# An adaLN block with attention and routed experts: the condition is flipped ahead of its silu, and batch 0's set-up is rearranged

## The edit

Six things, named a to f below:

- a: `cond` is loaded by ACT's queue instead of SP's. PE flips it as it comes; exp, 1 + exp, reciprocal and product then run on 128 partitions of 16 elements, and the product writes `silu_t` itself. The copy of L887 and its semaphores go.
- b: SP issues x of batch 0 first, then the modulation weights, then x of batch 1.
- c: for batch 0 ACT normalises tiles 0 and 1 only, DVE tiles 2 and 3, behind the statistics of batch 1; PE flips each tile as it is ready.
- d: the column products go to `mixed[0]` instead of `side[1]`, so that the flips no longer wait for DVE's copies.
- e: the two gate products move behind the flips of batch 0.
- f: batch 0's gate row is no longer read back from memory: PE spreads it by a product with a column of `ident` (16 partitions to 128), ACT copies it out of PSUM behind `query`, and `values` of batch 0 waits for that copy.

```diff
@@ sync
-            sp.dma_start(cond[:], c_in).then_inc(cond_loaded, 16)
+            load_x(batch_at(0))
             sp.dma_start(wmod_sb[:], wmod).then_inc(s_small2, 16)
-            for n in range(2):
-                load_x(batch_at(n))
+            load_x(batch_at(1))
...
             def load_gate1(b):
-                if not real(b):
+                if not real(b) or b.n == 0:
                     return
@@ tensor
-            pe.wait_ge(s_silu, 1)
+            pe.wait_ge(cond_loaded, 16)
             pe.wait_ge(s_consts, 1)
-            nc.tensor.transpose(side[0][:, 0:B], silu[:], ident[0:B, 0:B]).then_inc(s_silu_tp, 1)
+            nc.tensor.transpose(side[0][:, 0:B], cond[:], ident[0:B, 0:B]).then_inc(cond_flipped, 1)
             pe.wait_ge(s_silu_t, 1)
             pe.wait_ge(s_small2, 16)
             for n, part in enumerate((0, 1, 3, 4)):
-                last = nc.tensor.matmul(side[1][:, n * B:(n + 1) * B], wmod_sb[:, part * H:(part + 1) * H],
+                last = nc.tensor.matmul(mixed[0][:, n * B:(n + 1) * B], wmod_sb[:, part * H:(part + 1) * H],
                                         silu_t[:], start=True, stop=True)
             last.then_inc(s_cols, 1)
...
-                pe.wait_ge(xn_ready, b.n + 1)
-
-                if b.n == 0:
-                    pe.wait_ge(s_dve0, 6)
+                wait(pe, xn_ready, b.n)
                 wait(pe, v_ready, b.n)
                 for j in range(J):
+                    if b.n == 0:
+                        pe.wait_ge((xn0_act, xn0_dve)[j // 2], j % 2 + 1)
                     last = nc.tensor.transpose(side[1][:, j * P:(j + 1) * P], xn[:, j, :], ident[:])
                 last.then_inc(xn_flipped, 1)
+                if b.n == 0:
+                    gate_products()
...
             def flip_v(b):
+                if b.n == 0:
+                    pe.wait_ge(s_mod, 1)
+                    nc.tensor.matmul(flipped[1][:, 0:H], ident[0:B, 0:1].to_broadcast([B, P]), gate_rows[:, 0:H],
+                                     start=True, stop=True).then_inc(gate0_spread, 1)
@@ scalar
-            act.wait_ge(cond_loaded, 16)
-            nc.scalar.activation(cond_e[:], cond[:], ACT.Exp, scale=-1.0).then_inc(s_cond_e, 1)
+            act.dma_start(cond[:], c_in).then_inc(cond_loaded, 16)
+            act.wait_ge(cond_flipped, 1)
+            nc.scalar.activation(cond_e[:], side[0][:, 0:B], ACT.Exp, scale=-1.0).then_inc(s_cond_e, 1)
...
-                for j in range(J):
+                for j in range(J // 2 if b.n == 0 else J):
                     last = nc.scalar.activation(xn[:, j, :], x_tile[:, b.x, j, :], ACT.Identity,
                                                 bias=offset1[:, b.p, j:j + 1], scale=rstd1[:, b.p, j:j + 1])
-                last.then_inc(xn_ready, 1)
+                    if b.n == 0:
+                        last.then_inc(xn0_act, 1)
+                if b.n > 0:
+                    last.then_inc(xn_ready, 1)
...
+                if b.n == 0:
+                    act.wait_ge(gate0_spread, 1)
+                    nc.scalar.activation(gate1[:, 0, :], flipped[1][:, 0:H], ACT.Copy).then_inc(gate0_kept, 1)
@@ vector
-            nc.vector.tensor_tensor(silu[:], cond[:], cond_s[:], ALU.mult).then_inc(s_silu, 1)
+            nc.vector.tensor_tensor(silu_t[:], side[0][:, 0:B], cond_s[:], ALU.mult).then_inc(s_silu_t, 1)
             ln1(batch_at(0))
             variance1(batch_at(0))
-            dve.wait_ge(s_silu_tp, 1)
-            nc.vector.tensor_copy(silu_t[:], side[0][:, 0:B]).then_inc(s_silu_t, 1)
             ln1(batch_at(1))
+            dve.wait_ge(offset1_ready, 1)
+            for j in range(J // 2, J):
+                nc.vector.tensor_scalar(xn[:, j, :], x_tile[:, 0, j, :], rstd1[:, 0, j:j + 1], offset1[:, 0, j:j + 1],
+                                        ALU.mult, ALU.add).then_inc(xn0_dve, 1)
             variance1(batch_at(1))
...
-                dve.wait_ge(gate1_loaded[b.p], 16 * (b.h + 1))
+                if b.n == 0:
+                    dve.wait_ge(gate0_kept, 1)
+                else:
+                    dve.wait_ge(gate1_loaded[b.p], 16 * (b.h + b.p))
```

More of the change, by code:

```diff
@@ L93, in adaln_block @@
         cond = sb("cond", [B, H])
[L94 to L97, removed]
+        cond_e = sb("cond_e", [P, B])
+        cond_d = sb("cond_d", [P, B])
+        cond_s = sb("cond_s", [P, B])
         silu_t = sb("silu_t", [P, B])
@@ L215, in adaln_block @@
         s_cond_e = sem("s_cond_e")
-        s_silu = sem("s_silu")
-        s_silu_tp = sem("s_silu_tp")
+        cond_flipped = sem("cond_flipped")
+        gate0_spread = sem("gate0_spread")
+        gate0_kept = sem("gate0_kept")
         s_silu_t = sem("s_silu_t")
@@ L236, in adaln_block @@
         xn_ready = sem("xn_ready")
+        xn0_act = sem("xn0_act")
+        xn0_dve = sem("xn0_dve")
         xn_flipped = sem("xn_flipped")
@@ L462, in flip_xn, with gate_products @@
                     return
-                pe.wait_ge(xn_ready, b.n + 1)
-                if b.n == 0:
-                    pe.wait_ge(s_dve0, 6)
+                wait(pe, xn_ready, b.n)
                 wait(pe, v_ready, b.n)
                 for j in range(J):
+                    if b.n == 0:
+                        pe.wait_ge((xn0_act, xn0_dve)[j // 2], j % 2 + 1)
                     last = nc.tensor.transpose(side[1][:, j * P:(j + 1) * P], xn[:, j, :], ident[:])
                 last.then_inc(xn_flipped, 1)
+                if b.n == 0:
+                    gate_products()
+            def gate_products():
+                for n, part in enumerate((2, 5)):
+                    last = nc.tensor.matmul(mixed[1][0:B, n * H:(n + 1) * H], silu_t[:],
+                                            wmod_sb[:, part * H:(part + 1) * H], start=True, stop=True)
+                last.then_inc(s_rowsp, 1)
             def project(b):
@@ L882, in _ @@
             dve.wait_ge(s_dve0, 2)
-            nc.vector.tensor_tensor(silu[:], cond[:], cond_s[:], ALU.mult).then_inc(s_silu, 1)
+            nc.vector.tensor_tensor(silu_t[:], side[0][:, 0:B], cond_s[:], ALU.mult).then_inc(s_silu_t, 1)
             ln1(batch_at(0))
             variance1(batch_at(0))
-            dve.wait_ge(s_silu_tp, 1)
-            nc.vector.tensor_copy(silu_t[:], side[0][:, 0:B]).then_inc(s_silu_t, 1)
             ln1(batch_at(1))
+            dve.wait_ge(offset1_ready, 1)
+            for j in range(J // 2, J):
+                nc.vector.tensor_scalar(xn[:, j, :], x_tile[:, 0, j, :], rstd1[:, 0, j:j + 1], offset1[:, 0, j:j + 1],
+                                        ALU.mult, ALU.add).then_inc(xn0_dve, 1)
             variance1(batch_at(1))
             dve.wait_ge(s_cols, 1)
[L892 to L895, removed]
+            nc.vector.tensor_copy(shift1[:], mixed[0][:, 0:B]).then_inc(s_dve0, 1)
+            nc.vector.tensor_scalar_add(scale1[:], mixed[0][:, B:2 * B], 1.0).then_inc(s_dve0, 1)
+            nc.vector.tensor_copy(shift2[:], mixed[0][:, 2 * B:3 * B]).then_inc(s_dve0, 1)
+            nc.vector.tensor_scalar_add(scale2[:], mixed[0][:, 3 * B:4 * B], 1.0).then_inc(s_dve0, 1)
             dve.wait_ge(s_rowsp, 1)
```

## What the kernel has to compute

```python
x = L0_attn_inputs                                        # [16, 512, 128]
mod = (silu(L0_c) @ L0_wmod).reshape(16, 6, 1, 128)       # L0_c: [16, 128], the condition
sa, ca, ga, sb, cb, gb = (mod[:, n] for n in range(6))
ga = (2 * (ga >= 0) - 1) * maximum(abs(ga), 0.25)         # gb likewise
h = layernorm(x) * (1 + ca) + sa
x = x + ga * attention(h)       # Q = K = V = h @ Wq + bq, softmax over 512 keys
h = layernorm(x) * (1 + cb) + sb
x = x + gb * experts(h)         # sigmoid router, one of 8 experts for each token, gelu
```

## The kernel as it stood

| | |
|---|---|
| median of 3 runs | 354.4 us (354.29 to 354.92) |
| profiled execution | 354.34 us |
| its span, first to last instruction | 352.6 us |
| PE, DVE, ACT, POOL busy, share of the span | 92%, 79%, 63%, 55% |

### One profiled run, no edit

One profiled execution on the slowest core, in us unless ns is written; L12 is line 12 of the kernel. 1 busy time (PEld: TensorE's weight loads), 2 busy tenths in 40 slices (PEclk: granted clock), 3 DMA queues, 4 the chain that ended last, 5 costly groups with the idle time before them and its releaser, 6 DMA issues.

```text
span 352.6 us, 8419 instructions
## 1 busy us (share of the span) xinstructions
PE 325.0 (92%) x2578; PEld 299.6 (85%) x2578; DVE 278.9 (79%) x1114; ACT 223.5 (63%) x477; POOL 193.1 (55%) x224
## 2 busy tenths in 40 slices
PE   2799999999999999999989898899999999999960
PEld 2388788889888988898878798899999999999960
DVE  5378898898889888988997896899897777877730
ACT  2589987888788878887866585654445454434320
POOL 5016467545754575457525445877566556565661
PEclk9999999999999999999999999999999999999995
DMA  3394124337653666943536612664989554454300
GB/s 113 116 256 104 44 68 131 100 112 121 146 105 104 123 128 188 249 138 111 105 91 224 231 50 87 186 205 134 289 259 307 166 171 120 127 139 125 93 21 4
DMA packets 34493, 49.27 MB, mean 140 GB/s; under 512 B 4320, under 2 KB 26115, under 8 KB 34448
## 3 DMA queue, kind: packets, MB, share of 16 engines
q1 hardware_dynamic: 27504, 31.74, 37.0%
q0 software_dynamic: 6368, 16.92, 12.9%
q10 hardware_dynamic: 576, 0.07, 0.1%
HBM read 28.21 MB, written 20.96 MB: 139 GB/s over the span
## 4 chain that ended last, share of the span: by engine, by line
PE 70%; DVE 13%; ACT 6%; issue 5%; DVEq 2%; DMA 1%; POOL 1%; POOLq 0%; SPq 0%; ACTq 0%
PE mixed L625 14%; PE mixed L525 12%; PE flipped L512 6%; PE side L479 4%; PE scores L502 3%; PE scores L500 3%; PE scores L501 3%; PE side L545 3%; PE side L469 2%; PE scores L609 2%; PE scores L610 2%; PE scores L608 2%; PE side L537 2%; PE side L487 2%; PE flipped L609 2%
## 5 line engine op out<-in xcount | busy, mean ns | idle before, releaser
L1406 POOL DMA_INDIRECT sorted_rows<-payload,slots x64 | 63.9, 998 | 79.8 <-DVE slots L1044 64.9
L1433 POOL DMA_INDIRECT out_dram<-y_out,tokens x71 | 74.9, 1055 | 42.4 <-DVE y_out L1105 25.8
L625 PE MATMUL mixed<-down_slot,hidden 128*128 128x128 f32 x568 | 70.1, 276 | 2.5 <-ACT hidden L804 2.5
L625 PEld LDWEIGHTS mixed<-down_slot,hidden 128*128 128x128 f32 x568 | 66.5, 192 | 3.0 <-ACT hidden L804 3.0
L525 PE MATMUL mixed<-v_sb,probs_t 128*128 128x128 f32 x512 | 69.0, 278 | 0.0
L747 ACT ACTIVATE probs<-scores,row_max 128x512 f32<-128x512 f32 x64 | 44.0, 687 | 35.1 <-DVE row_max L937 33.4
L525 PEld LDWEIGHTS mixed<-v_sb,probs_t 128*128 128x128 f32 x512 | 62.2, 192 | 0.2
L937 DVE TENSOR_REDUCE row_max<-scores 128x1 f32<-128x512 f32 x64 | 44.1, 688 | 19.0 <-PE scores L502 19.0
L789 ACT ACTIVATE f_hi<-side 128x256 fp32r<-128x256 f32 (+1 forms) x39 | 14.3, 366 | 42.8 <-PE side L587 42.8
L512 PE MATMUL flipped<-ident,probs 128*128 128x128 f32 x256 | 39.1, 275 | 0.4 <-ACT probs L747 0.3
L755 ACT ACTIVATE probs_t<-flipped 128x512 f32<-128x512 f32 x64 | 37.9, 594 | 0.0
(11 more groups left out here) (187 smaller groups left out, 768.7 us busy)
## 6 DMA issues: line engine op xcount, KB each, us to landing
rows<-sorted_rows SPq DMA_DIRECT2D x32, 388.0 KB, 3.7
x_tile<-in_L_attn_inputs_dram SPq DMA_DIRECT2D x16, 256.0 KB, 3.2
payload<-stored_gates SPq DMA_DIRECT2D x16, 256.0 KB, 9.3
sorted_rows<-pad_rows SPq DMA_DIRECT2D x9, 388.0 KB, 4.6
w_parts<-in_L_ffn_W_dram SPq DMA_DIRECT2D x1, 2048.0 KB, 8.8
rows<-sorted_rows SPq DMA_DIRECT2D x7, 194.0 KB, 2.6
out_dram<-y_out,tokens POOLq DMA_INDIRECT x71
gate<-stored_gates SPq DMA_DIRECT2D x16, 64.0 KB, 5.8
```

The costliest lines, as they stand in the source:

```text
L625: last = nc.tensor.matmul(mixed[t % 2][:, u * H:(u + 1) * H], hidden[:, t % 2, f, u * P:(u + 1) * P], down_slot[:, t % 3, f, :], start=(f ...
L1406: nc.gpsimd.indirect_dma_start(rows_dram, bass.IndirectOffsetOnAxis(ap=slots[:, c:c + 1], axis=0), payload[:, b.q, j, :], None).then_inc(s ...
L1433: nc.gpsimd.indirect_dma_start(out_rows, bass.IndirectOffsetOnAxis(ap=tokens[:, t % RING, u:u + 1], axis=0), y_out[:, t % RING, u, :], Non ...
```

## Expected

PE's own work was taken to bound the kernel from 15.22 us on, behind a single set-up thread through all engines. 354.34 - 1.77 (set-up) - 0.8 (clock) = 351.8 us, range 351.0 to 353.4.

## Measured

New time over old: 0.993, so faster.

| | before | after |
|---|---|---|
| median | 354.54 us (354.11 to 354.92, 6 runs) | 352.22 us (351.40 to 352.93, 6 runs) |
| ratio | | 0.993, 95% interval 0.9914 to 0.9945 |
| profiled execution, its span | 354.34, 352.6 | 352.24, 350.5 |

What follows compares the result with a forecast made beforehand.

Steps and rivals of the forecast that it cites:

- The sum up to the query's end: Batch 0's set-up: 0.82 + 0.82 + 0.23 - 0.1 = 1.77 us earlier, query's end at 13.3 instead of 15.07.
- the 3.1 that was the bound: Condition's load on ACT's queue: another tiny load there took 3.1 us, which would mean landing at 3.9.
- The clock's step: PE from the query's end to the score products: upper clock level from about 12 us, worth 0.8, bounds 0 and 1.25.
- Gapless from the flips to the projection's end: PE in the set-up: no gap from 8.1 to 12.0, 3.9 us, so the upper clock level was expected from about 12.
- the later rise: Rival on PE's clock: rise only from the query on (352.6) or as before at 18.4 (353.2); chance 0.28.
- the prediction's own sign of being wrong: PE's first score products: costing 0.43 each, instead of the expected 0.23, would show the forecast wrong.
- that rival: The later clock rise on PE: lead stays 1.77, 352.6, or 353.2 with the rise at 18.4; chance 0.28.
- Carried to the end: Loop behind 18 us: PE's own work in nearly all slices, so the whole lead was carried to the end.
- a late condition: Rival on the condition's load: landing at 3.9 gives back 1.0, 352.8 with early rise, 353.6 without; chance 0.13.
- a slower kernel: Rival on DVE's wait for the condition: landing from about 5.5 on makes the kernel slower, 355.2; chance 0.04.

Runs made afterwards that it cites:

- e5: Changed kernel with batch 0's statistics and variance ahead of the condition's three steps on DVE; 351.56 us, ratio 0.9916 to the kernel before.
- e8: Changed kernel with the condition loaded by SP's queue again, as its first transfer ahead of x0; 351.77 us, ratio 0.9923 to the kernel before.
- e10: Changed kernel with SP issuing the modulation weights before x0 and x1 again; 352.84 us, ratio 0.9956 to the kernel before.
- e2: Changed kernel with ACT normalising all four tiles of batch 0 and PE waiting for all; 353.58 us, ratio 0.9974 to the kernel before.
- e6: Changed kernel with the two gate products right behind the column products again; 352.87 us, ratio 0.9945 to the kernel before.
- e3: Changed kernel with batch 0's gate row read back from memory again; 355.68 us, ratio 1.0033 to the kernel before.
- e1: The changed kernel run again, nothing altered; 352.34 us, ratio 0.9943 to the kernel before.
- e4: Changed kernel with 15 idle flips of the identity in four gaps of PE; 351.85 us, ratio 0.9933 to the kernel before.
- e7: Changed kernel with one idle product of 192 to 320 columns in each of four PE gaps; 351.94 us, ratio 0.9920 to the kernel before.
- e11: e5 with three idle flips behind the spread of the gate row on PE; 351.87 us, ratio 0.9922 to the kernel before.

## Looking back

### Why the prediction was right, and where it was not

- **The sum up to the query's end** held step by step: statistics 4.28 (4.25 said), normalisation 7.21 (7.19), flips 9.04 (8.95), projection 9.93 (9.9), query's end 13.31 (13.3).
- *a* came out at 0.79 of 0.82 by luck, by errors that cancel: the condition landed at 3.1, not 2.9; its chain took 1.25 instead of 1.32 (whose terms add up to 1.33 to 1.37; the exponential took 0.18, not 0.25); and the statistics start 0.08 before the listed end of its last step, not 0.03 behind it. That DVE's queue passes the wait on to the statistics is shown by e5, and that the load's place on ACT's queue cost 0.37 there by e8. The Trainium skill's rule cited in the prediction (DMA: Bandwidth & Descriptors, Issuing engines are not separate DMA queues), that the issuer gives a transfer no engines of its own, agrees with the landing in so far as ACT's queue did not bring SP's pace. The condition's load took 2.3 beside x0, against 1.7 on SP's in the earlier trace rows, and not the 3.1 that was the bound.
- *b*: x0 landed at 3.5 and did not bind; undone (e10), it binds at 4.6.
- *c*: 0.82 + 0.23 was summed, e2 gives about 1.0.
- *e*: 0.1 was taken; e6 shows 0.02 on the path.
- *f* was costed at nothing, and as the condition for the lead; e3 shows that, and that its absence costs 3.5 us against the changed kernel, more than the whole lead.
- **The clock's step failed** as a forecast for each execution. "Gapless from the flips to the projection's end" did bring the rise before 12.3 in five profiles (e1, e4, e5, e8, e10), among them e1's of the changed kernel itself. There 0.8 was the right size: from the query's end to the first row maximum e1 takes 1.78 and the first profile 2.55, and the span of e1 is 0.83 under the first profile's. But in the changed kernel's other two profiles, and in e2, e3, e7 and e11, the same stretch brought none, and the rise came between 16.09 and 23.01. So of the changed kernel's three profiled executions two went the way of the later rise and one that of the forecast, and the prediction's own sign of being wrong, first score products at 0.43, stood in the first profile (14.54). The Trainium skill's sentence that the moment varies from run to run (TensorE: Matmul & The Clock Gate, Part 1), cited there beside that rival, agrees with the three profiles of the same kernel: 11.12, 16.32, 16.82.
- **The nearness of the number is in part luck.** The first profile's 352.24 holds nothing of the 0.8 ahead of its first exponential; it is the 1.77 of the sum, and 0.3 that stands in no term of the sum, 0.2 of it the time for which DVE stood idle in the profile before. The median 352.22 lies between the forecast's 351.8 and that rival's 352.6, over executions that rose early and late.
- **Carried to the end**: yes; 1.76 at the first exponential, 1.78 at 43.9 us, and 1.76 to 1.80 at every row maximum from 21.7 to 174 us of the time before.
- The rivals of a late condition and of a slower kernel did not come; what would have made the kernel slower was the gate row's load, had it stayed.

Open remains what decides, in an execution of the same kernel, between a rise in the projection and one in the scores.

### What to carry to other kernels

In front of a loop that one engine bounds, a set-up is a single thread through all engines, and a step taken off that thread came out unshortened here (1.76 at the first exponential, 1.77 at 174 us); sum it hand-over by hand-over, with the order within each engine's queue. Look for the transfer that is just in time before the change: it becomes the bound as soon as the rest moves (e3), and a product and a copy can replace it. Two executions of one kernel that began the projection within 0.03 us of each other were 1.1 us apart at the first exponential, through the moment of the clock's rise, and 0.8 at the end; so compare profiles with the same moment of rise. And before a late gain is credited to an early change, look for where it arises: 0.2 of it was a wait in the one profile of the kernel before.

### What the runs showed of the hardware that was not expected

- The changed kernel's times spread by 1.5 us (351.4 to 352.9), and two profiles of it, 0.83 us apart in span, differ by a clock that rose at 11.12 or at 16.32.
- A wait of PE ahead of the rise costs more than itself: in e3, 2.3 us at V times gate (16.86 against 14.58) became 3.5 us of the median, with the rise at 23.01.
- PE can be listed as busy without a gap for 8 us (e7, 7.81 to 16.09) and for 10.8 us (e11, 5.63 to 16.45) before the clock rises.
